# Splitting the output keys in the first stage, and moving two VectorE steps of the routed stages

## The edit

It does three things. (1) The raw output keys are loaded during the first stage, one piece beside each pair of tiles from the fifth pair on, into A's buffers, whose allocation moves from stage `b` to the layer; ten of the 16 pieces are split at the end of that stage, by ScalarE in three portions (2, 4 and 4 pieces) between its last steps, and by GpSimd. The other six are split in stage `b`, in slots 2 and 3 of the two cycles before the first tile. The first tile's A waits for 8 pieces and the second tile's for all 16, where the first waited for all. (2) In the stages `b` of both layers GpSimd also computes the low half of group 5, in slot 1; in slot 2 its sums of pairs come ahead of low half 6. (3) VectorE adds into x in slot 5 before it chooses the indices and makes the next right-hand one-hot matrix, where it did so after them.

```diff
+        A = c.sb("A", [P, 2, NJ, P])
...
+        EARLY = 10 if SPLIT_KEYS else 0
...
+            HIGHS = LOWS = {(-2, 2): 2, (-2, 3): 2, (-1, 2): 1, (-1, 3): 1}
-                HIGHS = LOWS = {(-2, 2): 2, (-2, 3): 2, (-2, 4): 2, (-1, 0): 2, (-1, 1): 3, (-1, 2): 3, (-1, 3): 2}
...
                         for j in key_pieces(i):
                             if j + RAW < PIECES:
                                 load_keys(sp, j + RAW)
+                        if SPLIT_KEYS and HEAD <= i < PIECES:
+                            load_odd(sp, i - HEAD)
...
+                    for i in range(PIECES - HEAD, PIECES) if SPLIT_KEYS else ():
+                        load_odd(sp, i)
...
+                    for i in range(EARLY):
+                        odd_low(pool, i)
...
                     pairs_of(act, FOLDS[-1], PAIRS, yT_pair)
+                    for i in range(min(2, EARLY)):
+                        odd_high(act, i)
 
                     act.wait_ge(var_ready, 1)
                     act.activation(rt[:], rv[:], ACT.Sqrt).then_inc(root_ready, 1)
+                    for i in range(2, min(6, EARLY)):
+                        odd_high(act, i)
 
                     act.wait_ge(affine_ready, 1)
                     for h in range(DH):
                         act.activation(wcp[:, 0, h, :], wc[:, h, :], ACT.Identity, scale=xscale[:, h:h + 1]
                                        ).then_inc(scaled_high, 1)
+                    for i in range(6, EARLY):
+                        odd_high(act, i)
...
-            POOL_LOWS = (0, 6, 7)
+            POOL_LOWS = (0, 5, 6, 7)
...
+                            if s == 1 and has(t):
+                                low(t, 5)
                             if s == 2:
-                                if has(t):
-                                    low(t, 6)
                                 if has(u):
                                     sums(u)
                                 if has(t):
+                                    low(t, 6)
+                                if has(t):
                                     low(t, 7)
...
-                        if SPLIT_KEYS and t == -LEAD:
-                            for n in range(ODD):
-                                load_odd(n)
...
-                                if c == 0 and SPLIT_KEYS:
-
-                                    act.wait_ge(out_low, PIECES)
+                                if c < 2 and SPLIT_KEYS:
+
+                                    act.wait_ge(out_low, (c + 1) * PIECES // 2)
...
+                            if s == 5 and has(c - 1):
+                                add_x(c - 1)
                             if s == 5 and has(u):
                                 choose(u)
...
-                            if s == 5 and has(c - 1):
-                                add_x(c - 1)
```

More of the change, by code:

```diff
@@ L204, in peer_ffn @@
         KEYS = tuple((buf, which, part) for which, buf in enumerate((keyin, keyout)) for part in range(2))
+        raw_out = (A[:].rearrange("p v j n -> p (v j n)").rearrange("p (i n) -> p i n", n=PIECE) if SPLIT_KEYS
+                   else c.sb("raw_out", [P, RING, PIECE]))
+        EARLY = 10 if SPLIT_KEYS else 0
+        RAWS = PIECES if SPLIT_KEYS else RING
+        out_in = [c.sem(f"out_in{k}") for k in range(RAWS)]
+        out_high, out_low = c.sem("out_high"), c.sem("out_low")
+        if SPLIT_KEYS:
+            key_rows = key_out.rearrange("(c j) d -> c (j d)", j=NJ)
+            ODD, ODD_SCALE = PIECES, KS
+            odd_src = lambda i: key_rows[:, i * PIECE:(i + 1) * PIECE]
+            odd_dst = lambda part, i: piece_of(keyout, part, i)
+            HIGHS = LOWS = {(-2, 2): 2, (-2, 3): 2, (-1, 2): 1, (-1, 3): 1}
+        else:
+            expert_w, ewp, ODD_SCALE = experts_to
+            EP = expert_w.shape[0] // 2
+            ODD = DH * EP
+            odd_src = lambda i: expert_w[2 * (i % EP):2 * (i % EP) + 2, (i // EP) * P:(i // EP + 1) * P, :].rearrange(
+                "e p f -> p e f")
+            odd_dst = lambda part, i: ewp[:, part, i // EP, (i % EP) * PIECE:(i % EP + 1) * PIECE]
+            HIGHS = {(c, 7): 1 for c in range(1, ODD + 1)}
+            LOWS = {(c + 1, 3): 1 for c in range(1, ODD + 1)}
@@ new lines, in peer_ffn, with pieces, load_odd @@
+        assert sum(HIGHS.values()) == sum(LOWS.values()) == ODD - EARLY and JG * P == PIECE
+        def pieces(table, c, s):
+            first = EARLY + sum(n for at, n in table.items() if at < (c, s))
+            return range(first, first + table.get((c, s), 0))
+        def load_odd(sp, i):
+            wait_count(sp, out_low, i - RAWS + 1)
+            dst = raw_out[:, i % RAWS, :] if SPLIT_KEYS else raw_out[:, i % RAWS, :].rearrange("p (e f) -> p e f", e=2)
+            sp.dma_start(dst, odd_src(i)).then_inc(out_in[i % RAWS], 16)
@@ new lines, in odd_high, with odd_low @@
+        def odd_high(act, i):
+            act.wait_ge(out_in[i % RAWS], 16 * (i // RAWS + 1))
+            act.activation(odd_dst(0, i), raw_out[:, i % RAWS, :], ACT.Copy, scale=ODD_SCALE)
+            act.activation(raw_out[:, i % RAWS, :], raw_out[:, i % RAWS, :], ACT.Copy, scale=ODD_SCALE
+                           ).then_inc(out_high, 1)
+        def odd_low(pool, i):
+            pool.wait_ge(out_high, i + 1)
+            pool.tensor_tensor(odd_dst(1, i), raw_out[:, i % RAWS, :], odd_dst(0, i),
+                               ALU.subtract).then_inc(out_low, 1)
@@ L223, in peer_ffn @@
             RAW = 4
-            raw = a.sb("raw", [P, RAW, PIECE])
+            raw = a.sb("raw", [P, RAW, PIECE]) if SPLIT_KEYS else None
             psT = a.ps("psT", [P, RY, 512])
@@ L496, in peer_ffn @@
             right = b.sb("right", [P, 2, 2, HM, NJ], F16)
-            A = b.sb("A", [P, 2, NJ, P])
-            raw_out = (A[:].rearrange("p v j n -> p (v j n)").rearrange("p (i n) -> p i n", n=PIECE) if SPLIT_KEYS
-                       else b.sb("raw_out", [P, RING, PIECE]))
             GP = b.sb("GP", [P, RING, 2, JG * P], F16)
-            POOL_LOWS = (0, 6, 7)
+            POOL_LOWS = (0, 5, 6, 7)
             PRODS = 4
@@ L624, in low @@
                                            ).then_inc(pool_low_ready, 1)
[L626 to L631, removed]
                     for c in cycles:
@@ L645, in _ @@
                                 if has(t):
+                                    low(t, 6)
+                                if has(t):
                                     low(t, 7)
-                            odd_low(c, s)
+                            for i in pieces(LOWS, c, s):
+                                odd_low(pool, i)
                             if s == 4:
@@ L655, in _ @@
                 def _(sp):
[L656 to L660, removed]
                     for t in steps:
@@ L667, in _ @@
                             load_y(sp, u)
-                        if SPLIT_KEYS and t == -LEAD:
-                            for n in range(ODD):
-                                load_odd(n)
                         if not SPLIT_KEYS and 0 <= t < ODD:
-                            load_odd(t)
+                            load_odd(sp, t)
                         if SPLIT_KEYS and 0 <= t < len(KEYS):
@@ L788, in _ @@
                 def _(act):
[L789 to L796, removed]
                     def gelu(t, g):
@@ L890, in _ @@
                                 index_values(u)
-                            split_high(c, s)
+                            for i in pieces(HIGHS, c, s):
+                                odd_high(act, i)
                 @block.vector
```

## What the kernel has to compute

```python
xn = (x - mu) * rsqrt(var + 1e-5) * gamma + beta      # over all 4096 rows
q = (xn @ w_q.T).reshape(b, n, 2, h, kd)...           # h = 8 heads, kd = 128
sim = einsum('pbnhd,hkpd->pbnhk', q, keys)            # 2 x 8 x 64 similarities a row
s, i = top_k(sim, 8)
all_scores = sx[..., :, None] + sy[..., None, :]      # 8 x 8 pairs a head
scores, pk = top_k(all_scores, 8)
idx = ...                                             # 64 of 4096 experts a row
o = einsum('bnd,bnhkd->bnhk', inputs, key_in[idx])
o = gelu(o) * softmax(scores)
out = einsum('bnhk,bnhkd->bnd', o, key_out[idx])
```

## Where the time went without the edit

| | value |
|---|---|
| median time | 2487.09 us |
| profiled execution: its own time | 2497.93 us |
| profiled execution: span of its slowest core | 2496.2 us |
| spans of the eight cores | 2478.4 to 2496.2 us |
| mean granted TensorE clock of the eight cores | 0.927 to 0.941 |
| first stage, to the first instruction of `peer0b` | 0 to about 81.7 us |
| first to last product of activations and A in `peer0b` | 134.5 to 1068.4 us |

### One profiled run, no edit

The page is one execution under the profiler, slowest core; times in us unless marked ns, Lnnn a source line. Parts: engine busy times, 40 slices in busy tenths (PEclk is TensorE's granted clock), DMA queues, the critical chain, the costliest instruction groups (busy, mean ns, idle before and its releaser), DMA issues. The chain is left out here.

```text
span 2496.2 us, 76303 instructions; the slowest of 8 cores (2478.4 to 2496.2 us)
## 1 busy us (share of the span) xinstructions
PE 2171.6 (87%) x31046; PEld 1620.0 (65%) x31046; DVE 2079.3 (83%) x6715; ACT 1470.5 (59%) x2414; POOL 1338.5 (54%) x1320
## 2 busy tenths in 40 slices
PE   4389999999999999966999976699999989779997
PEld 3178888888888888833565654588888884343333
DVE  7778999999999999548989937899999947759874
ACT  4656767677766776544656534577776641026772
POOL 2467788788888878611434321488887841011110
PEclk7689999999999999977999975799999999988999
DMA  8411000000000000010000007000000000021110
GB/s 221 135 38 74 7 8 9 7 7 7 7 7 7 9 7 3 2 60 0 1 1 1 1 5 221 8 16 15 15 7 7 3 3 1 22 88 41 41 26 10
DMA packets 62015, 71.64 MB, mean 29 GB/s; under 512 B 31264, under 2 KB 53856, under 8 KB 60256
## 3 DMA queue, kind: packets, MB, share of 16 engines
q1 hardware_dynamic: 60824, 65.18, 8.9%
q10 hardware_dynamic: 840, 1.57, 0.2%
HBM read 47.55 MB, written 19.19 MB: 27 GB/s over the span
## 5 line engine op out<-in xcount | busy, mean ns | idle before, releaser
L616 POOL TENSOR_SCALAR peer0b_left<-peer0b_iota,peer0b_ixT 128x128 f16<-128x128 f16 x496 | 456.0, 939 | 0.0
L722 PE MATMUL peer0b_psX<-peer_keyout,peer0b_GP 128*128 128x256 f16 x3072 | 379.3, 273 | 29.1 <-DVE all_x L1077 25.2
L702 PE MATMUL peer0b_psO<-peer_yTp,peer_keyin 128*128 128x128 f16 x6144 | 391.6, 221 | 12.0 <-issue 11.9
L702 PEld LDWEIGHTS peer0b_psO<-peer_yTp,peer_keyin 128*128 128x128 f16 x6144 | 363.2, 99 | 31.2 <-issue 13.3
L722 PEld LDWEIGHTS peer0b_psX<-peer_keyout,peer0b_GP 128*128 128x128 f16 x3072 | 290.0, 98 | 64.7 <-issue 34.5
L807 ACT ACTIVATE peer0b_GP<-peer0b_prod 128x512 f16<-128x512 f32 x256 | 161.0, 629 | 189.4 <-DVE peer0b_prod L909 189.2
L909 DVE TENSOR_TENSOR peer0b_prod<-peer0b_psO,peer0b_A 128x512 f32<-128x512 f32 x256 | 174.0, 680 | 72.8 <-ACT peer0b_psO L801 71.7
L616 POOL TENSOR_SCALAR peer1b_left<-peer1b_iota,peer1b_ixT 128x128 f16<-128x128 f16 x240 | 221.7, 943 | 0.0
L722 PE MATMUL peer1b_psX<-peer_keyout,peer1b_GP 128*128 128x256 f16 x1536 | 188.8, 273 | 13.4 <-DVE all_x L1077 12.4
L801 ACT ACTIVATE peer0b_psO<-peer0b_psO 128x512 f32<-128x512 f32 x256 | 148.0, 578 | 88.9 <-PE peer0b_psO L702 88.1
L702 PE MATMUL peer1b_psO<-peer_yTp,peer_keyin 128*128 128x128 f16 x3072 | 196.4, 221 | 2.9 <-issue 2.9
(11 more groups left out here) (439 smaller groups left out, 4908.8 us busy)
## 6 DMA issues: line engine op xcount, KB each, us to landing
peer_yTp<-yT_scratch SPq DMA_DIRECT2D x48, 128.0 KB, 2.1
all_x<-in_x SPq DMA_DIRECT2D x4, 1024.0 KB, 12.8
peer0a_raw<-in_key_inT SPq DMA_DIRECT2D x16, 256.0 KB, 5.4
yT_scratch<-peer0a_yTh SPq DMA_DIRECT2D x16, 256.0 KB, 5.2
peer0b_A<-in_key_out SPq DMA_DIRECT2D x16, 256.0 KB, 7.7
keys_scratch<-peer_keyin SPq DMA_DIRECT2D x2, 2048.0 KB, 9.8
keys_scratch<-peer_keyout SPq DMA_DIRECT2D x2, 2048.0 KB, 8.8
peer_keyin<-keys_scratch SPq DMA_DIRECT2D x2, 2048.0 KB, 13.5
```

The source lines that it names most:

```text
L616: ins = pool.tensor_scalar(left[:, 1, n, :], iota128[:], ixT[:, v % 2, n:n + 1], None, ALU.is_equal)
L702: mm = pe.matmul(bank(t, g)[:, j * P:(j + 1) * P], keyin[:, kp, at:at + P], yTp[:, t % RT, yp, h, :], start=(j == 0 and h == 0 and n == 0) ...
L722: mm = pe.matmul(psX[:, t % 2, :], GP[:, g % RING, gp, j * P:(j + 1) * P], keyout[:, kp, jj * D:(jj + 1) * D], start=(jj == 0 and n == 0), ...
```

## Forecast, written ahead of the run

TensorE was taken to set the pace in the routed stages, VectorE close behind. From 2487 us, 41 us for the loops and 3 us for the start were subtracted, giving 2443 us, range 2426 to 2466 us.

## On the chip

The kernel now needs 0.5% less time.

The changed kernel takes 2476.12 us (median of six runs, 2473.01 at best) beside 2491.12 us for the kernel before in the same comparison. The ratio is 0.995, with a 95% interval of 0.9938 to 0.9961: about 12 us faster, where 44 were forecast, and outside the forecast range of 2426 to 2466 us. The ratio uses only the executions in which no die ran at a lower clock, four of the kernel before and five of the changed one, while the medians take in all six.

A forecast was written before the change was run, and what follows sets the result against it.

The forecast's parts named there:

- The step that failed: Routed stages: adding into x earlier removes most of TensorE's 37.6 us wait, counted as 0.85 us a tile, 41 us.
- the ceiling of the gain: Routed stages: all of TensorE's idle time, 42 us over the first, some 63 us with the second.
- Low half 5: Routed stages: moving it to GpSimd frees VectorE of 0.89 us a tile, keeping VectorE from becoming the new limit.
- The start: First stage and ramp: key pieces loaded and split earlier; ramp minus 8, first stage plus 5, 3 us gained.
- The strongest way to the other side: First stage 12 us later, late low half 5 makes TensorE wait 1.5 us a tile: 2540 us; slower 0.03.

## Afterwards

### Why the prediction was wrong

The direction, faster and within 2%, was right; the size was about a quarter of the forecast (12 us by the ratio, 44 forecast), and it lay outside the range. In what follows a tile's period is the time from one tile of a routed stage to the next, and a ring is a chain of engines, each waiting for the one before it, that comes back to its start a tile later.

**The step that failed** is the one that took a wait for a price: TensorE waited 37.6 us for VectorE's addition into x, "most of these 37.6 us should go", and that was counted as 0.85 us a tile, 41 us. The wait went as forecast, from 25.2 to about 1 us in the first loop and from 12.4 to 0.9 us in the second. The time didn't. With nothing but this addition moved up, the kernel took 1.0007 times the time before (0.9989 to 1.0025), a tile's period stayed at 29.08 us, and TensorE's builds of the routing matrix A waited 38.6 us for GpSimd's right-hand products instead of 9.3. The wait was slack beside a ring that doesn't lead through it.

**The main cause of the measured outcome** is that ring: VectorE's second right-hand one-hot matrix, GpSimd's two right-hand products, TensorE's second build of A, ScalarE's copies of it and the gelu behind them, and VectorE's work from the next tile's first product to its one-hot matrix. It set 29.08 us before the change and sets 28.63 after it, and only its piece with GpSimd's products changed: from the first product of a tile to the one-hot matrix, from there to the end of GpSimd's products and from there to the next tile's first product it took 18.57 + 5.03 + 5.47 us before and 18.58 + 4.59 + 5.47 after. That it still binds was shown by one exchange of two VectorE instructions, which left the work as it was. The one-hot matrix came 1.13 us earlier, GpSimd's products took 0.91 us longer beside another VectorE instruction, and the period fell by the 0.22 us that were left, to 28.41; the first loop took 914.0 instead of 921.7 us. TensorE's idle time, taken as the ceiling of the gain (63 us), was what this ring left over, and none of it was to be had without shortening the ring. That TensorE and VectorE were both busy for about 190 of 200 us did not make either of them the limit.

**Low half 5**, the low half of the product for the sixth group of experts, was forecast to serve by freeing 0.89 us of VectorE time a tile. That figure was the mean of five low halves a tile; this one took 1.62 us. VectorE was freed of it (busy 180.2 of 200 us, 189.7 before), but that wasn't what paid: VectorE stood idle for 0.92 us a tile behind it before the change and for 2.02 us after. Low half 5 had collided with GpSimd's right-hand products, and without it the second of these took 1.93 us instead of 2.38: 0.45 us, which is the whole fall of the period. In the forecast it was the lesser part, a precaution. Given to GpSimd alone, without the addition moved, it gained 9.8 us over both loops, and the addition alone lost 4.9; the two together gained 18.7. With low half 5 moved and the addition left behind, the period was 28.94 us, so the wait for the addition binds as soon as the other ring is shortened, for 0.31 us a tile. That is what moving the addition was worth, in place of 0.85. That GpSimd would take low half 5 in time, where it waited before, held.

**The start** was forecast as 3 us gained: the ramp, from the end of the first stage to the first product of activations and A, shorter by 8, and the first stage longer by 5. It cost 3.9 us (ramp -4.5, first stage +8.4); with the start put back and the loops left changed, stage and ramp took 3.6 us less than with both. The part of the first stage that was missed is VectorE's chain behind the batch statistics. Its steps of 0.16 us took up to 1.12 us beside GpSimd's subtractions, 4.0 us in all. With the subtractions held back behind the chain the steps were at 0.16 us again, but the stage ended no earlier (91.1 us against 90.2), since the last subtraction ends it in both. So the 4.0 us can't be had by that order, and what the stage holds is some 11 us of GpSimd work that has no free place at its end. From the end of the chain to the last instruction of the stage it is another 1.5 us longer than before (8.4 us, 6.9 before). About 3 us more came ahead of the chain: the last pair of tiles was copied at 69.1 us instead of 66.0, with ScalarE waiting for stores of earlier pairs (5.5 us in six waits; 2.1 before) and for key pieces (7.3 us; 5.8 before), while the DMA engines moved 278 GB/s from 60 to 80 us instead of 124. That this is the traffic of the added loads was only argued; no run has the loads alone. Why the ramp gave 4.5 us and not 8 wasn't sought. GpSimd still paces a part of it: with the second pair of right-hand products on VectorE instead of GpSimd the ramp took 46.0 us instead of 48.4.

**The strongest way to the other side**, the first stage 12 us later, low half 5 late and a new wait of 1.5 us a tile, didn't happen: the first stage took 8.4 us longer, and with low half 5 moved alone the period fell by 0.14 us. A new wait of 0.7 to 0.8 us a tile did come, behind the same right-hand products, but in place of the old one. Its price was also added up too high: 12 us and 48 waits of 1.5 us in place of the 37.6 us give 2533 us, not 2540.

**What stays open**: four to six of the 31 intervals of the first loop are over 0.6 us longer than the median, before as after, and they put the mean about 0.5 us above it. Their cause wasn't sought, nor why there are seven to nine of them when only the addition is moved, which is what made that kernel's first loop 3.9 us longer at an equal period.

### What to carry to other kernels

Where several engines pass a tile round, take the period from the trace (a tile's first instruction to the next tile's) and follow one full turn through the waits of every engine; a wait on the busiest engine is worth its time only if the turn leads through it, and two rings of nearly equal length (here 28.94 us, once the other was shortened from 29.08 to 28.63) hide behind each other, so that a part tried alone may show nothing. A ring that binds shows by this: a change in one of its pieces comes back in full in the period, and the other pieces stay as they are. Ask of each VectorE or GpSimd instruction near the ring what the other one runs at that moment: here the end of one collision gave 0.45 us a tile, and VectorE, freed of 9.5 us in 200, only stood idle for longer. Work put "into a gap" at the end of a stage also sits beside the small steps of the other engine, which took 4.0 us longer here.

### What the runs showed of the hardware

The collision of VectorE and GpSimd costs by instruction and not by size. A VectorE step on two elements a partition took 1.03 us beside GpSimd's subtractions and 0.16 us without them. That a step got through behind each subtraction, and not behind all four, shows in their starts, 1.1 to 1.2 us apart. The Trainium skill's page "SBUF — State Buffer" (section "SBUF: two separate sides") says that whichever of the two starts first holds the shared ports for its whole instruction. The trace agrees: the held steps end at 76.95, 78.06 and 79.16 us, one subtraction (1.12 us) apart.

It works in both directions: GpSimd's product of 1.93 us took 2.38 behind VectorE's low half and 2.84 beside its left-hand matrix, and ten subtractions took 13.12 us instead of 11.2 beside VectorE's scaling. It did not touch the product with A, which reads one operand from PSUM: none of the 256 of the first layer took over 0.70 us, on any core of any of the kernels.

The periods of a tile were equal on all eight cores to a few hundredths of a microsecond, while spans of whole cores of one kernel differed by 8 us and more. For a question about a loop the period is the sharper measure by far: it told 28.41 from 28.63 us, where the ratios of whole runs, taken in the same comparison, were 0.9892 and 0.9894.
